# Last layer of a fused GNN: output rows by one-hot products and picked steps in place of an indirect scatter

**Profiler page.** The page is one execution under the profiler, slowest core; times in us unless marked ns, Lnnn a source line. Parts: engine busy times, 40 slices in busy tenths (PEclk is TensorE's granted clock), DMA queues, the critical chain, the costliest instruction groups (busy, mean ns, idle before and its releaser), DMA issues. The chain is left out here.

```text
span 3989.4 us, 32485 instructions
## 1 busy us (share of the span) xinstructions
PE 2100.7 (53%) x9590; PEld 1530.9 (38%) x9590; DVE 2132.7 (53%) x5051; ACT 814.2 (20%) x2047; POOL 2897.3 (73%) x2945
## 2 busy tenths in 40 slices
PE   1990006666588888367699986666652111111111
PEld 0220004444466767366466664555541111111111
DVE  4997817777766666699433333888861111111111
ACT  0001203333223222122233332333320000000000
POOL 5777777777577777188777775777757777777777
PEclk9995555555578788666799997666665555555555
DMA  4003514444422222122244443333320000000000
GB/s 109 14 14 105 160 44 125 128 130 133 124 53 64 61 66 61 36 80 80 86 142 146 144 143 94 104 102 102 103 87 17 16 17 18 18 18 17 19 19 13
DMA packets 252822, 300.57 MB, mean 75 GB/s; under 512 B 63116, under 2 KB 151590, under 8 KB 252620
## 3 DMA queue, kind: packets, MB, share of 16 engines
q1 hardware_dynamic: 164834, 254.84, 20.2%
q0 software_dynamic: 87808, 43.64, 8.0%
HBM read 164.65 MB, written 135.88 MB: 75 GB/s over the span
## 5 line engine op out<-in xcount | busy, mean ns | idle before, releaser
L366 POOL DMA_INDIRECT dest_ring<-x,dst_index x392 | 407.5, 1040 | 155.2 <-issue 118.8
L366 POOL DMA_INDIRECT l1a_ring<-table,table_index x392 | 393.8, 1004 | 143.2 <-issue 119.2
L366 POOL DMA_INDIRECT l2b_ring<-table2b,table_index x392 | 382.1, 975 | 147.7 <-issue 119.1
L2064 POOL DMA_INDIRECT out<-l_out,store_rows x392 | 392.0, 1000 | 119.4 <-issue 119.4
L366 POOL DMA_INDIRECT l_ring<-table,table_index x392 | 373.2, 952 | 143.3 <-issue 119.1
L366 POOL DMA_INDIRECT l_ring<-table,src_index x392 | 381.2, 972 | 126.1 <-issue 119.2
L366 POOL DMA_INDIRECT l2a_ring<-table,table_index x392 | 373.0, 952 | 122.5 <-issue 119.2
L429 DVE TENSOR_TENSOR_SCAN l_alone<-same,bank 128x256 f32<-128x256 bf16 x98 | 66.9, 683 | 672.7 <-PE bank L411 672.7
L411 PE MATMUL bank<-ident,l_ring 128*128 128x128 f32 x98 | 33.7, 448 | 716.8 <-DMA l_ring<-table,table_index 716.8
L411 PEld LDWEIGHTS bank<-ident,l_ring 128*128 128x128 f32 x98 | 14.2, 204 | 731.1 <-DMA l_ring<-table,table_index 731.1
L411 PE MATMUL bank<-ident,l_rows 128*128 128x128 f32 x98 | 33.7, 447 | 455.3 <-ACT l_rows L1061 455.3
(11 more groups left out here) (356 smaller groups left out, 6397.4 us busy)
## 6 DMA issues: line engine op xcount, KB each, us to landing
table<-dest_table SPq DMA_DIRECT2D x49, 264.0 KB, 3.3
l_n_h<-table SPq DMA_DIRECT2D x49, 264.0 KB, 3.1
dest_xin<-x SPq DMA_DIRECT2D x49, 256.0 KB, 3.0
l_n_x<-x SPq DMA_DIRECT2D x49, 256.0 KB, 4.0
nodes_after<-l_n_x SPq DMA_DIRECT2D x49, 256.0 KB
table<-l_n_out SPq DMA_DIRECT2D x49, 256.0 KB, 3.0
l1a_attr<-edge_attr SPq DMA_DIRECT2D x49, 256.0 KB, 3.3
edge_gaps<-l1a_gap SPq DMA_DIRECT2D x49, 256.0 KB
```

The lines of the kernel that those rows point to most:

```text
L366: pool.indirect_dma_start(out=ring[:, slot, q, :], out_offset=None, in_=table, in_offset=bass.IndirectOffsetOnAxis(ap=index[:, n * Q + q:n ...
L2064: pool.indirect_dma_start(out=d["out"], out_offset=bass.IndirectOffsetOnAxis(ap=k.store_rows[:, c.n, q:q + 1], axis=0), in_=out[:, c.slot, ...
```

**Starting point.**

- times of 3 runs: 3979.54 to 3993.91 us, median 3990.22 us
- span of the profiled execution: 3989.4 us
- GpSimd busy: 2897.3 us (73%)
- VectorE busy: 2132.7 us (53%)
- TensorE busy: 2100.7 us (53%)
- ScalarE busy: 814.2 us (20%)
- chain that ended last: GpSimd 19% of the span, issue 6%

**Task.**

```python
h = relu(layernorm(x)); x = x + segment_sum(h[src], dst) @ W                       # layer 0
h = relu(layernorm(x)); x = x + attention(h, edge_attr, src, dst)                  # layer 1
h = relu(layernorm(x)); x = x + sage_conv(relu(sage_conv(h)))                      # layer 2
h = relu(layernorm(x)); deg = count(dst) + 1                                       # layer 3
g = (h * rsqrt(deg)) @ W.T
x = x + relu((segment_sum(g[src], dst) + g) * rsqrt(deg) + bias)
```

**Patch.** Layer 3 no longer scatters. Nodes lie in tiles of 128 consecutive numbers, and every DRAM table of nodes is permuted so that node n has row (n mod 128)\*784 + n div 128. A plan, made on VectorE during the first half of layer 2, merges the 392 tiles of edges with the 784 tiles of nodes into 1175 steps, in 74 blocks of 16. In a step, the edges of one tile that end a segment are multiplied on TensorE by a one-hot 128x128 matrix, made on VectorE, that puts each on the partition of its node; which edge tile it is comes from a register. A scan on VectorE adds up the steps that belong to one node tile. The last step of each node tile is copied out of the scanned ring by ScalarE (even chunks of 16 tiles) or GpSimd (odd ones), at addresses from registers. VectorE copies it over the rows of nodes that have edges, in the chunk of 2048 rows that the second half of layer 2 now writes to a scratch table, and the chunk is stored to the output. All blocks of steps stand in the turns given by step_turns: block b comes in turn 2b+2 up to block 23, then one block a turn. The picks of node chunk c wait for block c+25 (the last ones for block 73).

In layers 0 and 2 the work on nodes is moved three turns ahead of the work on edges. The preparation turns three lines instead of four, and computes rows of nodes from their numbers. The input is permuted, and the output permuted back, outside of the chip.

```diff
+LEAD = 3
+STEP = 16
+ACCS = 28
+HOTS = 3
...
+    def nodes(self, by=0):
+
+        return self.late(by - LEAD)
+
+
+def skewed(NC, depth, lead=0):
+
+    for t in range(-lead, NC + depth):
         yield Turn(NC, t)
...
+def row_of_node(dve, order, cols, node, low, high, row):
+
+    order.note(dve.tensor_scalar(low, node, P - 1, None, ALU.bitwise_and))
+    order.settle(dve.tensor_scalar(high, node, 7, None, ALU.arith_shift_right))
+    order.settle(dve.scalar_tensor_tensor(row, low, float(cols), high, ALU.mult, ALU.add))
...
+def dve_count(dve, order, plan, starts, at, out):
+
+
+    order.settle(dve.tensor_scalar(plan.reached[:], starts[:], plan.number[:, at:at + 1], None, ALU.is_le))
+    order.settle(dve.tensor_reduce(out, plan.reached[:], AX, ALU.add))
...
+                pool.wait_ge(*k.planned.at(1))
+                for g in range(k.PLANS):
+                    pool.indirect_dma_start(out=k.step_ends[:, g, :], out_offset=None, in_=k.end_nodes,
+                                            in_offset=bass.IndirectOffsetOnAxis(ap=k.step_tile[:, g:g + 1], axis=0)
+                                            ).then_inc(k.ends_gathered.sem, 16)
...
+def step_turns(k):
+
+
+    turns = []
+    for b in range(k.BLOCKS):
+        ready = min((b * STEP + STEP - 1) // Q, k.NC - 1) + 1
+        turns.append(max(ready, turns[-1] + 1) if turns else ready)
+    return turns
+
+
+def node_block(k, c):
+
+    return min((c * NODE_COLS + NODE_COLS - 1 + k.TE - 1) // STEP, k.BLOCKS - 1)
+
+
+def load_list(eng, name, row, top):
+
+    registers = [eng.alloc_register(f"{name}_{n}") for n in range(row.shape[1])]
+    eng.load(registers, row)
+    return [bass.RuntimeValue.of_register_unchecked(r).with_bounds(min_val=0, max_val=top) for r in registers]
+
+
 def layer3(k):
 
 
     nc, d, NC = k.nc, k.d, k.NC
+    BANKS, BASES = 6, 3
+    turns = step_turns(k)
     with ExitStack() as ctx:
         sb = allocator(k, ctx, "l3")
         ring = sb("ring", [P, SLOTS, Q, F])
         own = sb("own", [P, RING, SPAN])
         t = sb("t", [P, Q, F])
-        out = sb("out", [P, SLOTS, Q, F])
         s = SumTiles(sb)
         columns, carry, projected = k.bank[0][:, 0:SPAN], k.bank[0][:, SPAN:SPAN + 1], k.bank[1][:, 0:SPAN]
+        steps = [k.bank[2 + n] for n in range(BANKS)]
...
+        hot = sb("hot", [P, HOTS, STEP, P])
+        acc = sb("acc", [P, ACCS, LINE])
...
+        picks = sb("picks", [P, RING, NODE_COLS, F])
+        base = sb("base", [P, BASES, NODE_COLS, F])
 
         with nc.Block() as block:
             @block.gpsimd
             def _(pool):
-                for turn in skewed(NC, 2):
-                    for c in turn.late(0):
-                        if c.slot_again:
-                            pool.wait_ge(*k.columns_ready.at(c.n - SLOTS + 1))
-                        gather(pool, k, k.t3, ring, k.table_index, c.n, c.slot)
-                    for c in turn.late(2):
-                        pool.wait_ge(*k.e_out.at(c.n + 1))
-                        pool.sem_inc(k.gather_started.sem, 1)
-                        for q in range(Q):
-                            pool.indirect_dma_start(
-                                out=d["out"], out_offset=bass.IndirectOffsetOnAxis(ap=k.store_rows[:, c.n, q:q + 1], axis=0),
-                                in_=out[:, c.slot, q, :], in_offset=None, bounds_check=k.NP - 1, oob_is_err=False
-                            ).then_inc(k.scattered[c.slot].sem, 16)
-                wait_ring(pool, k.scattered, NC)
+                for c, slot, i in chunks(NC, ring=SLOTS):
+                    if c >= SLOTS:
+                        pool.wait_ge(*k.columns_ready.at(c - SLOTS + 1))
+                    gather(pool, k, k.t3, ring, k.table_index, c, slot)
+                pool.wait_ge(*k.lists_loaded.at(4))
+                for c in range(1, NC, 2):
+                    if c >= RING:
+                        pool.wait_ge(*k.chosen.at(c - RING + 1))
+                    pool.wait_ge(*k.steps_summed.at(node_block(k, c) + 1))
+                    at = load_list(pool, f"slot{c}", slots[c:c + 1, :], ACCS * LINE - LINE + STEP - 1)
+                    for n in range(NODE_COLS):
+                        last = pool.tensor_copy(picks[:, c % RING, n, :], acc_all[:, bass.ds(at[n], F, STEP)])
+                    last.then_inc(k.picked[1].sem, 1)
+
+            @block.scalar
+            def _(act):
+                act.wait_ge(*k.lists_loaded.at(4))
+                for c in range(0, NC, 2):
+                    if c >= RING:
+                        act.wait_ge(*k.chosen.at(c - RING + 1))
+                    act.wait_ge(*k.steps_summed.at(node_block(k, c) + 1))
+                    at = load_list(act, f"slot{c}", slots[c:c + 1, :], ACCS * LINE - LINE + STEP - 1)
+                    for n in range(NODE_COLS):
+                        last = act.activation(picks[:, c % RING, n, :], acc_all[:, bass.ds(at[n], F, STEP)], ACT.Copy)
+                    last.then_inc(k.picked[0].sem, 1)
 
             @block.tensor
             def _(pe):
-                for turn in skewed(NC, 0):
-                    for c in turn.late(0):
+                state = k.state[:].rearrange("p c (q f) -> p (c q) f", f=F)
+                pe.wait_ge(*k.shifted.at(1))
+                for g in range(k.PLANS):
+                    last = pe.transpose(steps[g // 4][:, g % 4 * P:(g % 4 + 1) * P], k.step_ends[:, g, :], k.ident[:])
+                last.then_inc(k.turned.sem, 1)
+                pe.wait_ge(*k.lists_loaded.at(4))
+                pe.wait_ge(*k.turned_used.at(1))
+                for turn in range(turns[-1] + 1):
+                    for c in Turn(NC, turn).late(0):
...
+                    for b in [b for b, at in enumerate(turns) if at == turn]:
+                        pe.wait_ge(*k.e_out.at(min((b * STEP + STEP - 1) // Q, NC - 1) + 1))
+                        pe.wait_ge(*k.hot_ready.at(b + 1))
+                        if b >= BANKS:
+                            pe.wait_ge(*k.steps_summed.at(b - BANKS + 1))
+                        at = load_list(pe, f"row{b}", rows[b:b + 1, :], k.TE - 1)
+                        for n in range(STEP):
+                            last = pe.matmul(steps[b % BANKS][:, n::STEP], hot[:, b % HOTS, n, :],
+                                             flat(state[:, bass.ds(at[n], 1), :]), start=True, stop=True)
+                        last.then_inc(k.merged.sem, 1)
 
             @block.vector
             def _(dve):
                 order = k.dve
+
+                def one_hot(b):
+                    if b >= HOTS:
+                        dve.wait_ge(*k.merged.at(b - HOTS + 1))
+                    dve.tensor_tensor(hot[:, b % HOTS, :, :], count[:].unsqueeze(1).to_broadcast([P, STEP, P]),
+                                      spread(targets[:, b * STEP:(b + 1) * STEP], STEP, P), ALU.is_equal
+                                      ).then_inc(k.hot_ready.sem, 1)
+
+                    if b >= HOTS:
+                        dve.wait_ge(*k.steps_summed.at(b - HOTS + 1))
+                    order.note(dve.tensor_copy(flags[:, b % HOTS, :].rearrange("p (f s) -> p f s", s=STEP),
+                                               keep[:, b * STEP:(b + 1) * STEP].unsqueeze(1).to_broadcast([P, F, STEP])))
+
+                def sum_steps(b):
+
+                    first = steps[b % BANKS][:, 0::STEP]
+                    dve.wait_ge(*k.merged.at(b + 1))
+                    if b:
+                        dve.wait_ge(*k.steps_summed.at(b))
+                        before = acc[:, (b - 1) % ACCS, STEP - 1::STEP]
+                        order.settle(dve.scalar_tensor_tensor(first, before, keep_first[:, b:b + 1], first, ALU.mult, ALU.add))
+                    if b >= ACCS:
+                        dve.wait_ge(*k.picked[0].at((b - ACCS) // 2 + 1))
+                        dve.wait_ge(*k.picked[1].at((b - ACCS + 1) // 2))
+                    dve.tensor_tensor_scan(acc[:, b % ACCS, :], flags[:, b % HOTS, :], steps[b % BANKS][:], 0.0, ALU.mult, ALU.add
+                                           ).then_inc(k.steps_summed.sem, 1)
+
+                def choose(c):
+
+                    dve.wait_ge(*k.picked[c % 2].at(c // 2 + 1))
+                    dve.wait_ge(*k.base_loaded[c % BASES].at(c // BASES + 1))
+                    has = k.has_edges[:, c * NODE_COLS:(c + 1) * NODE_COLS]
+                    dve.copy_predicated(base[:, c % BASES, :, :], spread(has, NODE_COLS, F), picks[:, c % RING, :, :]
+                                        ).then_inc(k.chosen.sem, 1)
+
...
+                for b in range(HOTS - 1):
+                    one_hot(b)
+                chosen = 0
+                for turn in range(turns[-1] + 1):
+                    for c in Turn(NC, turn).late(0):
                         dve_scan_alone(dve, k, s, c.n, columns)
                         dve_scan(dve, k, c.n, columns, carry, s.sums[:])
                         dve.wait_ge(*k.projected.at(c.n + 1))
```

(78 more changed lines are left out.)

260 lines of the change are left out of this document (189 added, 71 removed).

**After the run.** The kernel now needs 3.6% less time.

The changed kernel took 3847.86 us (median of 4 runs, 3842.11 to 3849.63), the kernel before beside it 3991.73 us (median of 4 runs): ratio 0.9643, 95% interval 0.9621 to 0.9666. It is faster by 144 us, inside the range and 13 us from the forecast of 3835 us.

What follows compares the result with a forecast made beforehand. GpSimd's gathers and scatters were taken to bound layer 3; 490 + 20 + 348 + 15 = 873 us there saves 137, the lead some 20, planning gives back about 10: 3843 us, leaned to 3835 for a higher clock, range 3730 to 3950.

Steps and rivals of the forecast that it cites:

- The scatters cost 511 us: Layer 3, GpSimd's queue: removing the 392 scatters takes away 392 + 119 = 511 us.
- The tail: 49 blocks at 7.1 us, 348 us: Layer 3 behind the last gather: about 49 of 74 blocks remain, 49 x 7.1 = 348 us; TensorE takes 6.7 us a block.
- the danger by which a block was to take 10.5 us: Tail: register loads and addresses hold up TensorE's or the pickers' queues, 49 x 3.4 us more, about 4005 us; slower 0.07.
- VectorE at 5.4 us a block, just behind TensorE: Blocks of layer 3: one-hot 2.2 us, scan twice 0.75 us, flags, first column and choice about 1.7 us: 5.4 us.
- Picks by ScalarE and GpSimd fit into one block's time: Tail: a pick of 16 small copies has one block's time before VectorE waits; ScalarE makes it, GpSimd just about.
- A higher clock of TensorE in the tail, for which 8 us were taken off: Tail: TensorE's clock may rise above 0.50, so the forecast leans from 3843 to 3835 us.
- Gathers 490 us and 20 us of slips from the chunk's round trip: Layer 3: gathers stay at 392 x 1.25 = 490 us; 20 us allowed for slips, with a chunk's round trip about 7 us.
- Layer 3: 873 us: Whole of layer 3: 490 + 20 + 348 + 15 for its ends = 873 us, 137 less than before.
- Layers 0 and 2 give 20 us by the lead, and planning costs 10: Ahead of layer 3: the nodes' lead shortens the ends of layers 0 and 2 by some 20 us; planning gives back about 10.

**Why the prediction was right, and what it missed.**

The main cause of the 144 us: the 392 scatters of layer 3 stood on GpSimd's queue, which set the end, and the work in their place runs at less cost on TensorE. With the scatters alone left out, the kernel before fell by 504 us, to 3472.93 us. The change gives back 360 us of that. In layer 3 it adds 348.0 us, a tail of 51 blocks behind the last gather in which TensorE works without a gap, and 37 us by which the gathers take longer; some 20 us come back ahead of layer 3.

- **The scatters cost 511 us.** Right: 504 us measured.
- **The tail: 49 blocks at 7.1 us, 348 us.** That the total was exact is partly luck: it was 51 blocks at 6.82 us, two blocks more (23 ran beside the gathers, not 25) and each 0.28 us shorter. The mechanism was right. TensorE was to be the limit at 0.42 us a step; it was, at 0.427 us, for two pairs of a weight load and a matmul in float32, 0.213 us each. With one-hot matrices and edge rows in bfloat16 a block's 16 matmuls took 2.15 us and the kernel lost another 88 us, down to 4.94 us a block, near VectorE's own work. Its addresses came from registers in the same way, loaded in the same lists. So register loads and addresses, the danger by which a block was to take 10.5 us, did not set the pace of 6.82 us.
- **VectorE at 5.4 us a block, just behind TensorE.** Too much: its five instructions for a block took 4.75 us. The one-hot was put at 2.2 us by a fixed part that the row of 0.42 us for 256 elements does not show apart; it took 2.28 us. The scan of 512 elements took 1.22 us, not twice 0.75, and the rest 1.25 us, not 1.7. Behind TensorE this cost nothing.
- **Picks by ScalarE and GpSimd fit into one block's time.** Right: 2.45 us and up to 4.25 us, with about 1.3 us between the end of the scan and the first copy, against 6.83 us. By these times ScalarE could have made every pick; that was not tried. With TensorE sped up by bfloat16, VectorE waits 27 us for GpSimd's picks and 2 us for ScalarE's.
- **A higher clock of TensorE in the tail, for which 8 us were taken off.** Wrong. The granted clock stayed at 0.50, the level of 1.2 GHz, through all 348 us in which TensorE was 100% busy. The Trainium skill ("TensorE: Matmul & The Clock Gate", What's actually happening) says that the throttled clock is the default and that activity releases it; here activity without a gap, of matmuls with 32 columns each, did not, and the measurement decides.
- **Gathers 490 us and 20 us of slips from the chunk's round trip.** The gathers took 527 us from the first to the last, and no slip came from the round trip: in layer 3 GpSimd waited for no chunk, and its idle time between the gathers was the 119 us of issue gaps. The step that failed is the term of 490 us, which took the gather's price from a kernel in which VectorE had no long instruction beside it. Every one-hot of 2.28 us held up a gather by 1.4 to 1.5 us; 25 of them made 37 us. Without one-hots the gathers fell from 409.0 to 372.1 us busy and the kernel by 36 us. The Trainium skill ("SBUF — State Buffer", Who interferes with whom) says that VectorE and GpSimd share a pair of ports as an exclusive lock, which a VectorE instruction with two SBUF inputs takes too against a GpSimd one that reads SBUF. The one-hot has two such inputs, and by that rule the trace agrees: a gather begun inside it ended 0.83 us behind it, so nearly all of its usual 0.95 us came after. The same section says that a `tensor_tensor` did not stall DMAs issued by GpSimd in a probe; here one did, by 1.41 us, and the measurement decides. The gather reads its 128 row numbers from SBUF, which may be why; no run here shows which property of the one-hot it is.
- **Layer 3: 873 us.** It took 893.0 us, 20 more: 17 for the gathers (527 in place of 490 + 20) and 3 for its ends.
- **Layers 0 and 2 give 20 us by the lead, and planning costs 10.** With the lead put back to zero the kernel rose by 29 us, with some 10 us of uncertainty, and planning and preparation came to about 13 us in two traces. That leaves 16 us gained ahead of layer 3, where 10 were forecast and the traces before and after show 31. This start of layer 3 is rough in single traces: the kernel before and the same kernel without its scatters have the same code ahead of it and start it at 2977.5 and 2961.0 us. Against the second, the changed kernel with steps in bfloat16 and the one without one-hots, both with the lead, start it 11 and 19 us earlier. So half of the 31 us may be no effect of the change.

The 20 us too many in layer 3 and the 21 us too few ahead of it nearly cancelled in these traces, which made the forecast closer than its parts.

**What to carry to other kernels.**

An indirect scatter that shares its queue with gathers, where that queue sets the end, costs its full issue time, here 1.30 us for 128 rows; dense one-hot products on an idle engine can replace it, but count what can't start before the last gather: that tail was 70% of the price saved. For such products ask first which bits are needed: a float32 step cost 0.427 us and a bfloat16 step 0.13 us here. Price an instruction of GpSimd by rows in which VectorE does what it will do beside it.

**What the runs showed of the hardware.**

TensorE at 100% for 348 us stayed at a granted clock of 0.50, in float32; in bfloat16 at 44% busy (87.2 of 200 us) it was 0.50 too. A gather begun during the one-hot, a VectorE instruction of 2.28 us with two SBUF inputs, took 2.36 us in place of 0.95; GpSimd's small copies took 312 ns in the mean with the one-hots beside them and 237 ns without. With the steps in bfloat16 TensorE started a block 1.4 us after the one-hot made just before had ended (two blocks read: 3602.53 to 3603.92 us, 3608.23 to 3609.61 us), with no wait in the profile: I take it to be the load of 16 registers, which wasn't tried by itself; in float32 no such gap shows in the 348 us of the tail.
